# An embedding tower on one core: whole layer parts between the gram pieces, and a scratch write behind every gather

## The chip, the core and the metric

The kernel is one program on one NeuronCore of a Trainium2 chip. The metric is the device time of one execution in microseconds; lower is better. TensorE (PE in the profile) does the matmuls and loads its weights (PEld) beside them; VectorE is DVE, ScalarE is ACT, GpSimd is POOL, SyncE is SP. The engines run their own instruction streams and meet only through semaphores, which count up.

## The reference, cut to what matters

For 2048 samples, 26 tables are looked up (one row of 128 numbers each), all 27 features of a sample (dense and 26 rows) are multiplied with each other, and a tower of three layers follows:

```python
e = jnp.stack([tbl_0[ids[:, 0]], ..., tbl_25[ids[:, 25]]], axis=1)
combined = jnp.concatenate([dense[:, None, :], e], axis=1)             # 2048 x 27 x 128
interactions = jnp.einsum('bfd,bgd->bfg', combined, combined)
z = jnp.concatenate([dense, interactions[:, TRIU_I, TRIU_J]], axis=1)
h = jnp.concatenate([z, dense], axis=1)
h = jnp.maximum(h @ W_top1 + b_top1, 0.0)                              # 607 -> 512
h = jnp.maximum(h @ W_top2 + b_top2, 0.0)                              # 512 -> 256
y = h @ W_top3                                                         # 256 -> 1
```

## The kernel before

The 2048 samples are 16 tiles of 128; two tiles are a pair, and the layers run on pairs (256 columns). Features come in two ways.

- **Gathered.** 16 tables are gathered by GpSimd with one indirect DMA for each table and tile, so 256 gathers (L328), into `emb`, which has room for three tiles (`SLOTS`). TensorE turns them with the identity, four features at a time (`flip`, L346, groups k = 0 to 3), into the PSUM banks `flip_ps`, and ScalarE copies each group to `feats` (L544).
- **Looked up.** The 10 small tables stay in SBUF, split into `hi` and `lo`. VectorE compares the ids of the pair with row numbers and writes `marks` (L580: 86 of 256 columns a pair, 688 in all), and TensorE multiplies `hi` and `lo` with them (L364, `look_up`). ScalarE copies the results (L622) and counts them in `s_found`. Each half table looked up raises `s_looked`.

`gram` (L386) multiplies the 27 features of each sample with themselves, a tile in 8 pieces (`PIECES`), each 32 instructions here. It needs all groups of its tile copied, and VectorE's transposes of the tile before to have emptied `gram_ps`. VectorE transposes the result (L558) and unrolls it (L566, together `lay_out`), `pair_rows` turns it (L397), ScalarE copies it to `xT` (L642). `layer(i, q)` for q = 0 to 3 is the first layer (L412, L415: four matmuls a q), for q = 4 and 5 the second (L421: four each), `third_layer` the third (L430: two). ScalarE's `activate` (L649) follows each. Each fp32 matmul shows as two instructions.

**Order on TensorE.** A turn of the loop is: look-ups of pair i (with the flips of the even tile in it for i below 3, and the pair rows of the tile before); then `even_gram(i)`, the gram pieces of tile 2i with the flips of tile 2i + 1 and layers 0 to 3 of pair i - 1 between them; then `odd_gram(i)`, the pieces of tile 2i + 1 with the flips of tile 2i + 2, layers 4 and 5 and the third layer. Before, `parts` cut a layer into pieces of one to three of its matmuls, set by hand between the gram pieces. The last pair has no `odd_gram`: there the gram pieces of the last tile run in one go, then layers 4 and 5 of pair 6, and then the last pair's layers. The order of `flip` groups and look-ups on the PSUM banks (`turns`) is not touched. ScalarE's stream has the same work in the order in which TensorE raises the counts.

**Order on GpSimd.** GpSimd does only the gathers (apart from four writes of constants at the start). From tile 3 on, a group waits until the flips of the tile three before have emptied its room (`s_flip`). A gather also waits for a place in TensorE's work (`pace`): `places_of(i)` lists TensorE's steps of a pair with a length each (1.15 for a half table, 0.4 for a gram piece, 0.7 for a flip, 1.9 for a layer), and gather n of tile t is let go when TensorE has passed the place that lies `PACE_LEAD` = 0.7 pair before the gather's own share (16 t + n) / 32. The gathers with a due time at or below zero wait for no place. A gather that finds its waits satisfied goes at once.

**VectorE.** After `lay_out(2i)` it writes the marks of the next pair's first halves (`AHEAD`), as many as `marks` has room for (28 of the 86), without a wait that holds it; the rest follow `lay_out(2i + 1)` and each waits for the look-up that empties its room (`MARKS_BACK`).

```python
                    for f in features_in(k):
                        if pace(t, f - 1):
                            pool.wait_ge(*pace(t, f - 1))
                        nc.gpsimd.indirect_dma_start(
                            emb[:, v, (f - 1) * P:f * P], None, tables[order[f - 1]][:, :],
                            bass.IndirectOffsetOnAxis(ap=idx[:, t, order[f - 1]:order[f - 1] + 1], axis=0),
                        ).then_inc(s_emb[v][k], 16)
```

## Time and profile before

| | us |
|---|---|
| median of 3 executions (498.07 to 506.5) | 500.25 |
| the profiled execution's own time | 500.25 |
| its span, first to last instruction | 498.3 |
| TensorE busy with matmuls, with weight loads | 401.5, 336.5 |
| VectorE, ScalarE, GpSimd busy | 251.8, 136.5, 274.2 |
| mean granted TensorE clock, share of full | 0.908 |

Every row below is of the one profiled execution. "issue" as the cause of an idle time means that the profile shows nothing that ended it, "remote" that the count came with no instruction of this core beside it. A matmul's length overlaps the next one's start, so the distance of starts says what it costs. A gather's row is GpSimd's own work on it, without the transfer that follows.

### The profile page before, as it was taken

How to read it: one execution, taken by the hardware profiler on the slowest of the kernel's cores; microseconds unless marked ns; L12 is line 12 of the kernel's file. 1: busy time of each engine (PE TensorE's matmuls, PEld its weight loads, DVE VectorE, ACT ScalarE, POOL GpSimd, SP SyncE). 2: the span in 40 equal slices, each digit the busy share in tenths (PEclk: the TensorE clock that was granted, in tenths of full speed). 3: DMA queues.
4: the chain of work that ended last, by engine and by line, in shares of the span. 5: the costliest groups of instructions: out<-in, count | busy, mean ns of one | idle time of the engine just before them, and what ended most of it. 6: DMA issues, size and time to landing. Idle time of an engine off the chain costs nothing.

```text
span 498.3 us, 13947 instructions
## 1 busy us (share of the span) xinstructions
PE 401.5 (81%) x6192; PEld 336.5 (68%) x6192; DVE 251.8 (51%) x748; ACT 136.5 (27%) x195; POOL 274.2 (55%) x260
## 2 busy tenths in 40 slices
PE   1617855992889798989878988988888989799978
PEld 1516744992658785778656965778666976589766
DVE  4927831970077621677065922677064930878030
ACT  3306220230222422321331322321331322222422
POOL 6775754686446554766546654756457654652000
PEclk9956965798799799979998999988999899989999
DMA  7931431012111121121211121122211131111000
GB/s 274 373 109 34 135 104 31 18 52 76 29 39 44 34 91 38 31 65 44 90 39 34 46 94 39 29 63 69 68 29 45 37 100 34 37 38 28 3 3 1
DMA packets 13677, 31.72 MB, mean 64 GB/s; under 512 B 5301, under 2 KB 6205, under 8 KB 13618
## 3 DMA queue, kind: packets, MB, share of 16 engines
q0 software_dynamic: 8192, 16.79, 12.8%
q1 hardware_dynamic: 5426, 14.04, 7.9%
q8 instruction: 49, 0.80, 0.6%
q14 instruction: 10, 0.08, 0.0%
HBM read 30.81 MB, written 0.01 MB: 62 GB/s over the span
## 4 chain that ended last, share of the span: by engine, by line
PE 41%; another core or an unknown queue 26%; DVE 21%; issue 10%; ACT 1%; DMA 1%; SPq 0%
PE flip_ps L364 18%; DVE marks L580 17%; PE gram_ps L386 8%; PE flip_ps L346 4%; PE mlp_ps L421 4%; PE mlp_ps L412 4%; DVE lo L588 2%; DVE dots L558 1%; PE mlp_ps L430 1%; PE pairs_ps L397 1%; DMA feats<-small_rows 1%; PE mlp_ps L415 1%; ACT feats L622 1%; DVE pair_dots L566 0%
## 5 line engine op out<-in xcount | busy, mean ns | idle before, releaser
L328 POOL DMA_INDIRECT emb<-tbl,idx x256 | 274.0, 1070 | 179.4 <-issue 50.0
L580 DVE TENSOR_SCALAR marks<-id_cols,row_no 125x256 fp32r<-125x256 int16 x688 | 201.8, 368 | 38.2 <-remote 23.5
L364 PE MATMUL flip_ps<-marks,hi 125*128 125x256 f32 x688 | 183.3, 302 | 26.4 <-issue 23.2
L364 PE MATMUL flip_ps<-marks,lo 125*128 125x256 f32 x688 | 180.0, 298 | 14.2 <-issue 13.9
L364 PEld LDWEIGHTS flip_ps<-marks,hi 125*128 125x128 f32 x688 | 141.2, 205 | 33.6 <-issue 30.0
L364 PEld LDWEIGHTS flip_ps<-marks,lo 125*128 125x128 f32 x688 | 141.2, 205 | 18.5 <-issue 18.5
L558 DVE STREAM_TRANSPOSE dots<-gram_ps 128x864 f32<-128x864 f32 (+1 forms) x32 | 25.3, 828 | 183.7 <-remote 107.8
L386 PEld LDWEIGHTS gram_ps<-feats 128*27 128x27 f32 x4096 | 53.0, 111 | 90.1 <-issue 88.6
L386 PE MATMUL gram_ps<-feats 128*27 128x27 f32 x4096 | 69.8, 198 | 49.1 <-issue 37.3
L622 ACT COPY feats<-flip_ps 128x512 f32<-128x512 f32 x40 | 46.3, 1157 | 179.1 <-PE flip_ps L364 88.3
L544 ACT COPY feats<-flip_ps 128x512 f32<-128x512 f32 x64 | 45.1, 723 | 98.9 <-PE flip_ps L346 75.7
L412 PE MATMUL mlp_ps<-xT,w1p_sb 117*128 117x256 f32 x192 | 55.7, 404 | 0.5 <-ACT y_sb L657 0.5
L346 PE MATMUL flip_ps<-ident,emb 128*128 128x128 f32 x256 | 44.6, 304 | 4.7 <-ACT feats L622 4.3
L412 PEld LDWEIGHTS mlp_ps<-xT,w1p_sb 117*128 117x128 f32 x192 | 33.8, 197 | 4.5 <-ACT xT L642 1.0
L421 PE MATMUL mlp_ps<-hT,w_sb 128*128 128x256 f32 x128 | 34.9, 388 | 0.0
L346 PEld LDWEIGHTS flip_ps<-ident,emb 128*128 128x128 f32 x256 | 29.6, 150 | 7.8 <-ACT feats L622 5.1
L649 ACT ACTIVATE hT<-mlp_ps,b_sb 128x256 f32<-128x256 f32 x48 | 22.7, 474 | 40.7 <-PE mlp_ps L415 24.7
L421 PEld LDWEIGHTS mlp_ps<-hT,w_sb 128*128 128x128 f32 x128 | 21.9, 190 | 2.1
L415 PE MATMUL mlp_ps<-dense_sb,w1d_sb 128*128 128x256 f32 x64 | 19.8, 391 | 0.0
L642 ACT COPY xT<-pairs_ps 117x384 f32<-117x384 f32 x16 | 8.3, 518 | 18.2 <-PE pairs_ps L397 18.2
L566 DVE COPY pair_dots<-dots 128x351 f32<-128x351 f32 x16 | 12.5, 781 | 0.5
L415 PEld LDWEIGHTS mlp_ps<-dense_sb,w1d_sb 128*128 128x128 f32 x64 | 11.1, 191 | 1.2
(23 smaller groups left out, 65.1 us busy)
## 6 DMA issues: line engine op xcount, KB each, us to landing
id_cols<-ids_in_pairs SPq DMA_DIRECT2D x7, 640.0 KB
emb<-tbl,idx POOLq DMA_INDIRECT x256
feats<-small_rows SPq DMA_DIRECT2D x5, 512.0 KB, 5.5
dense_sb<-dense_columns SPq DMA_DIRECT2D x4, 256.0 KB
w1p_sb<-w_pairs SPq DMA_DIRECT2D x1, 702.0 KB
hT<-small_rows SPq DMA_DIRECT2D x1, 640.0 KB
w1p_sb<-small_rows SPq DMA_DIRECT2D x1, 640.0 KB
dots<-small_rows SPq DMA_DIRECT2D x1, 640.0 KB
```

The lines of the kernel that those rows point to most:

```text
L328: nc.gpsimd.indirect_dma_start(emb[:, v, (f - 1) * P:f * P], None, tables[order[f - 1]][:, :], bass.IndirectOffsetOnAxis(ap=idx[:, t, orde ...
L346: last = nc.tensor.transpose(flip_ps[:, m % FLIP_BANKS, (f - 1) % GROUP, :], emb[:, v, (f - 1) * P:f * P], ident[:, :])
L364: last = nc.tensor.matmul(flip_ps[:, m % FLIP_BANKS, 2 * (s % 2):2 * (s % 2) + 2, :], part[s][0:R[s], half * x + c, :], marks[0:R[s], MARK ...
L386: last = nc.tensor.matmul(gram_ps[QUAD * j:QUAD * j + F, n, 0:F], row, row, start=True, stop=True)
L412: last = nc.tensor.matmul(bank, w1p_sb[0:CHUNK, c, q * P:(q + 1) * P], xT[0:CHUNK, c, :, :], start=(c == 0), stop=False)
L415: last = nc.tensor.matmul(bank, w1d_sb[:, q * P:(q + 1) * P], dense_sb[:, i % DENSE_PAIRS, :], start=False, stop=True)
L421: last = nc.tensor.matmul(bank, w2_sb[:, c, (q - H1C) * P:(q - H1C + 1) * P], h1T[:, c, :], start=(c == 0), stop=(c == H1C - 1))
L544: copy(feats[:, u, :, 1 + GROUP * k:1 + GROUP * k + n], flip_ps[:, m % FLIP_BANKS, 0:n, :].rearrange("d f p -> d p f")).then_inc(s_kept[u], 1)
L558: nc.vector.transpose(dots[:, g0 * QUAD:(g0 + n) * QUAD].rearrange("p (g f) -> p g f", f=QUAD), gram_ps[:, :, 0:n].rearrange("p n g -> p g ...
L580: last = nc.vector.tensor_scalar(marks[0:R[s], MARKS_AT[h] + c, :], id_cols[0:R[s], s, :], row_no[0:R[s], s, half * x + c:half * x + c + 1 ...
L622: nc.scalar.copy(feats[:, :, :, f:f + n].rearrange("d u p f -> d f u p"), flip_ps[:, m % FLIP_BANKS, 0:2 * n, :].rearrange("d (f u) p -> d ...
L649: nc.scalar.activation(h[:, c, :], mlp_ps[:, q % 2, 0:2 * P], ACT.Relu, bias=b[:, c:c + 1]).then_inc(s_act, 1)
```

## The change

`PAUSE` = 192: behind every gather GpSimd writes zeros to a scratch tile `pause` of 128 partitions x 192 fp32 columns, and every gather but the first waits for the write behind the gather before it. On TensorE the layers are no longer cut: layer 0 stands ahead of the even tile's gram pieces as before, layers 1 to 3 whole behind its second, fourth and sixth, layer 4 ahead of the odd tile's first piece, layer 5 and the third layer between later pieces; flips and `pair_rows` of the odd tile move by a piece or two. In the last pair layer 4 of the pair before moves ahead of the last tile's gram pieces. `places_of` and ScalarE's order follow.

```diff
--- before.py
+++ after.py
@@ -20,6 +20,7 @@
 SLOTS = 3
 EARLY = 3
 PACE_LEAD = 0.7
+PAUSE = 192
 PIECES = 8
 FLIP_BANKS = 3
 MARK_CHUNKS = 28
@@ -80,7 +81,7 @@
     MARKS_BACK = [min(back for back in range(1, HALVES + 1) if marks_meet((h - back) % HALVES, h))
                   for h in range(HALVES)]
     AHEAD = max(h for h in range(1, HALVES + 1) if sum(SIZES[:h]) <= MARK_CHUNKS)
-    assert CHUNKS == 3 and H1C == 4 and H2C == 2 and GROUPS == 4
+    assert H1C == GROUPS == 4 and H2C == 2 and PIECES == 2 * GROUPS
 
     ctx = ExitStack()
     with ctx:
@@ -102,6 +103,7 @@
         id_cols = sb("id_cols", [P, LOOKED_UP, 2 * P], mybir.dt.int16)
         marks = sb("marks", [P, MARK_CHUNKS, 2 * P], fp32r)
         ident = sb("ident", [P, P])
+        pause = sb("pause", [P, PAUSE])
         feats = sb("feats", [P, 2, P, FEAT_PITCH])
         dots = sb("dots", [P, G_EXT * QUAD])
         pair_dots = sb("pair_dots", [P, F, HALF])
@@ -142,6 +144,7 @@
         mlp_ps = pb("mlp_ps", [P, 2, BANK])
 
         s_idx = [sem("first_idx_loaded"), sem("idx_loaded")]
+        s_paused = sem("pauses_over")
         s_ident = sem("ident_loaded")
         s_weights = sem("weights_loaded")
         s_w1_parts = sem("w1_dense_parts_loaded")
@@ -226,13 +229,12 @@
 
             even, odd, following = 2 * i, 2 * i + 1, 2 * i + 2
             places = [looks(h) for h in range(HALVES)] + part_of_layers(0)
-            places += [piece(even, 0)] + flips(odd, 0) + [piece(even, 1), piece(even, 2)] + flips(odd, 1)
-            places += part_of_layers(1) + [piece(even, 3), piece(even, 4)] + flips(odd, 2) + [piece(even, 5)]
-            places += part_of_layers(2) + [piece(even, 6)] + flips(odd, 3) + [piece(even, 7)] + part_of_layers(3)
-            places += [piece(odd, 0)] + flips(following, 0) + [piece(odd, 1)] + part_of_layers(4)
-            places += [piece(odd, 2)] + flips(following, 1) + [piece(odd, 3), piece(odd, 4)] + flips(following, 2)
-            places += part_of_layers(5) + [piece(odd, 5), piece(odd, 6)] + flips(following, 3)
-            return places + [piece(odd, 7)] + part_of_layers(6)
+            for k in range(GROUPS):
+                places += [piece(even, 2 * k)] + flips(odd, k) + [piece(even, 2 * k + 1)] + part_of_layers(k + 1)
+            places += [piece(odd, 0)] + flips(following, 0) + [piece(odd, 1)] + flips(following, 1)
+            places += [piece(odd, 2), piece(odd, 3)] + part_of_layers(H1C + 1) + [piece(odd, 4)]
+            places += flips(following, 2) + [piece(odd, 5)] + flips(following, 3) + [piece(odd, 6)]
+            return places + part_of_layers(H1C + H2C) + [piece(odd, 7)]
 
         reached = []
         for i in range(pairs):
@@ -325,10 +327,15 @@
                         if pace(t, f - 1):
 
                             pool.wait_ge(*pace(t, f - 1))
+                        if (t, f) != (0, 1):
+
+                            pool.wait_ge(s_paused, GATHERED * t + f - 1)
                         nc.gpsimd.indirect_dma_start(
                             emb[:, v, (f - 1) * P:f * P], None, tables[order[f - 1]][:, :],
                             bass.IndirectOffsetOnAxis(ap=idx[:, t, order[f - 1]:order[f - 1] + 1], axis=0),
                         ).then_inc(s_emb[v][k], 16)
+
+                        nc.gpsimd.memset(pause[:, :], 0.0).then_inc(s_paused, 1)
 
         @block.tensor
         def _(pe):
@@ -398,39 +405,37 @@
                                                ident[:, :])
                 last.then_inc(s_pairs, 1)
 
-            def layer(i, q, parts=range(4)):
+            def layer(i, q):
 
                 bank = mlp_ps[:, q % 2, 0:2 * P]
-                if q == 0 and 0 in parts:
+                if q == 0:
 
                     pe.wait_ge(s_xT, 2 * i + 2)
-                if q != 1 and (i or q) and 0 in parts:
+                if q != 1 and (i or q):
 
                     pe.wait_ge(s_act, STEPS * i + max(q - 1, 0))
-                for c in parts:
-                    if q < H1C and c < CHUNKS:
-                        last = nc.tensor.matmul(bank, w1p_sb[0:CHUNK, c, q * P:(q + 1) * P],
-                                                xT[0:CHUNK, c, :, :], start=(c == 0), stop=False)
-                    elif q < H1C:
-                        last = nc.tensor.matmul(bank, w1d_sb[:, q * P:(q + 1) * P],
-                                                dense_sb[:, i % DENSE_PAIRS, :], start=False, stop=True)
-                    else:
+                if q < H1C:
+                    for c in range(CHUNKS):
+                        nc.tensor.matmul(bank, w1p_sb[0:CHUNK, c, q * P:(q + 1) * P],
+                                         xT[0:CHUNK, c, :, :], start=(c == 0), stop=False)
+                    last = nc.tensor.matmul(bank, w1d_sb[:, q * P:(q + 1) * P],
+                                            dense_sb[:, i % DENSE_PAIRS, :], start=False, stop=True)
+                else:
+                    for c in range(H1C):
                         if q == H1C:
 
                             pe.wait_ge(s_act, STEPS * i + c + 1)
                         last = nc.tensor.matmul(bank, w2_sb[:, c, (q - H1C) * P:(q - H1C + 1) * P],
                                                 h1T[:, c, :], start=(c == 0), stop=(c == H1C - 1))
-                if 3 in parts:
-                    last.then_inc(s_mm, 1)
-
-            def third_layer(i, parts=range(H2C)):
-                for c in parts:
+                last.then_inc(s_mm, 1)
+
+            def third_layer(i):
+                for c in range(H2C):
 
                     pe.wait_ge(s_act, STEPS * i + H1C + c + 1)
                     last = nc.tensor.matmul(mlp_ps[0:1, 0, 0:2 * P], w3_sb[:, c:c + 1], h2T[:, c, :],
                                             start=(c == 0), stop=(c == H2C - 1))
-                if H2C - 1 in parts:
-                    last.then_inc(s_mm, 1)
+                last.then_inc(s_mm, 1)
 
             def looking_up(i, groups=range(LOOK_GROUPS)):
                 for k in groups:
@@ -449,27 +454,12 @@
 
 
                 layer(i - 1, 0)
-                gram(2 * i, 0)
-                flip(2 * i + 1, 0)
-                layer(i - 1, 1, range(0, 1))
-                gram(2 * i, 1)
-                layer(i - 1, 1, range(1, 3))
-                gram(2 * i, 2)
-                flip(2 * i + 1, 1)
-                layer(i - 1, 1, range(3, 4))
-                gram(2 * i, 3)
-                layer(i - 1, 2, range(0, 2))
-                gram(2 * i, 4)
-                flip(2 * i + 1, 2)
-                layer(i - 1, 2, range(2, 3))
-                gram(2 * i, 5)
-                layer(i - 1, 2, range(3, 4))
-                layer(i - 1, 3, range(0, 1))
-                gram(2 * i, 6)
-                flip(2 * i + 1, 3)
-                layer(i - 1, 3, range(1, 2))
-                gram(2 * i, 7)
-                layer(i - 1, 3, range(2, 4))
+                for k in range(GROUPS):
+                    gram(2 * i, 2 * k)
+                    flip(2 * i + 1, k)
+                    gram(2 * i, 2 * k + 1)
+                    if k + 1 < H1C:
+                        layer(i - 1, k + 1)
 
             def odd_gram(i):
 
@@ -478,27 +468,22 @@
                     if i + 1 >= EARLY:
                         flip(2 * i + 2, k)
 
-                layer(i - 1, 4, range(0, 2))
+                layer(i - 1, H1C)
                 gram(2 * i + 1, 0)
                 next_flip(0)
-                layer(i - 1, 4, range(2, 3))
                 gram(2 * i + 1, 1)
+                next_flip(1)
+                gram(2 * i + 1, 2)
                 pair_rows(2 * i)
-                layer(i - 1, 4, range(3, 4))
-                gram(2 * i + 1, 2)
-                next_flip(1)
-                layer(i - 1, 5, range(0, 1))
                 gram(2 * i + 1, 3)
-                layer(i - 1, 5, range(1, 3))
+                layer(i - 1, H1C + 1)
                 gram(2 * i + 1, 4)
                 next_flip(2)
-                layer(i - 1, 5, range(3, 4))
                 gram(2 * i + 1, 5)
-                third_layer(i - 1, range(0, 1))
+                next_flip(3)
                 gram(2 * i + 1, 6)
-                next_flip(3)
+                third_layer(i - 1)
                 gram(2 * i + 1, 7)
-                third_layer(i - 1, range(1, 2))
 
             pe.wait_ge(s_zeroed, 1)
             last = pairs - 1
@@ -525,12 +510,12 @@
                     odd_gram(i)
 
 
+            layer(last - 1, H1C)
             for part in range(PIECES):
                 gram(tiles - 1, part)
                 if part == 3:
                     pair_rows(tiles - 2)
-            layer(last - 1, 4)
-            layer(last - 1, 5)
+            layer(last - 1, H1C + 1)
             pair_rows(tiles - 1)
             third_layer(last - 1)
             for q in range(H1C + H2C):
@@ -692,26 +677,20 @@
                     continue
                 if i == 1:
                     act.wait_ge(s_weights, 16 * 5)
-                activate(i - 1, range(0, 1))
-                keep_all(2 * i + 1, range(0, 2))
-                activate(i - 1, range(1, 2))
-                keep_all(2 * i + 1, range(2, 3))
-                activate(i - 1, range(2, 3))
-                keep_all(2 * i + 1, range(3, GROUPS))
-                activate(i - 1, range(3, H1C))
+                for k in range(GROUPS):
+                    activate(i - 1, range(k, k + 1))
+                    keep_all(2 * i + 1, range(k, k + 1))
+                activate(i - 1, range(H1C, H1C + 1))
                 if i + 1 < pairs:
                     if i + 1 >= EARLY:
-                        keep_all(2 * i + 2, range(0, 1))
+                        keep_all(2 * i + 2, range(0, 2))
                     keep_pairs(2 * i)
-                    activate(i - 1, range(H1C, H1C + 1))
-                    if i + 1 >= EARLY:
-                        keep_all(2 * i + 2, range(1, 3))
                     activate(i - 1, range(H1C + 1, H1C + H2C))
                     if i + 1 >= EARLY:
-                        keep_all(2 * i + 2, range(3, GROUPS))
+                        keep_all(2 * i + 2, range(2, GROUPS))
                     keep_y(i - 1)
             keep_pairs(tiles - 2)
-            activate(pairs - 2, range(H1C, H1C + H2C))
+            activate(pairs - 2, range(H1C + 1, H1C + H2C))
             keep_pairs(tiles - 1)
             keep_y(pairs - 2)
             activate(pairs - 1, range(H1C + H2C))
```

## Rows read from the trace of the kernel before

**Rows 1.** The page: busy time of each engine; the chain that ended last.

```profile
PE 401.5 (81%) x6192; PEld 336.5 (68%) x6192; DVE 251.8 (51%) x748; ACT 136.5 (27%) x195; POOL 274.2 (55%) x260
...
PE 41%; another core or an unknown queue 26%; DVE 21%; issue 10%; ACT 1%; DMA 1%; SPq 0%
```

**Rows 2.** Windows, look-ups of pairs 2 to 7: length, PE, PEld, DVE, ACT, POOL, clock, DMA.

```profile
151.73:181.52 29.79, 25.89 (x192) 25.08 (x193) 19.58 (x61) 8.47 (x11) 16.86 (x18) 0.89 0.21 63
208.11:236.75 28.64, 25.72 (x177) 24.10 (x177) 19.71 (x61) 5.91 (x8) 18.39 (x20) 0.88 0.21 54
269.54:291.28 21.74, 21.68 (x175) 21.20 (x176) 19.85 (x61) 5.97 (x7) 13.85 (x15) 0.98 0.19 49
319.80:349.10 29.30, 25.47 (x177) 24.21 (x177) 19.78 (x61) 5.90 (x8) 18.08 (x20) 0.88 0.25 66
377.26:404.52 27.26, 23.71 (x176) 22.82 (x176) 19.73 (x61) 5.93 (x8) 17.10 (x19) 0.94 0.19 47
438.92:460.78 21.86, 21.86 (x177) 21.78 (x176) 19.23 (x61) 5.95 (x7) 9.53 (x10) 0.95 0.13 34
```

**Rows 3.** Timeline, 121 to 126 us: start, length, instruction, idle time before it.

```profile
121.34 0.94 POOL L328 DMA_INDIRECT emb<-tbl,idx  x1 [0.30 <-issue]
...
124.03 1.08 ACT L622 COPY feats<-flip_ps 128x512 f32<-128x512 f32 x1 [13.87 <-remote]
...
125.22 0.58 PE L386 MATMUL gram_ps<-feats 128*27 128x27 f32 x29 [9.84 <-issue]
```

**Rows 4.** Timeline, 214 to 218 us.

```profile
214.76 0.94 POOL L328 DMA_INDIRECT emb<-tbl,idx  x1 [0.30 <-issue]
...
217.24 8.83 DVE L580 TENSOR_SCALAR marks<-id_cols,row_no 125x256 fp32r<-125x256 int16 x29 [3.10 <-remote]
```

**Rows 5.** Timeline, 307 to 311 us: the change from even to odd tile.

```profile
307.00 0.95 POOL L328 DMA_INDIRECT emb<-tbl,idx  x1 [0.30 <-issue]
...
308.64 1.58 DVE L558 STREAM_TRANSPOSE dots<-gram_ps 128x864 f32<-128x864 f32 x2 [18.71 <-remote]
...
308.88 0.94 POOL L328 DMA_INDIRECT emb<-tbl,idx  x1 [0.93 <-remote]
...
310.37 0.42 PE L386 MATMUL gram_ps<-feats 128*27 128x27 f32 x32 [1.55 <-DVE dots L558]
```

**Rows 6.** The page's groups: the gathers and the marks.

```profile
L328 POOL DMA_INDIRECT emb<-tbl,idx x256 | 274.0, 1070 | 179.4 <-issue 50.0
L580 DVE TENSOR_SCALAR marks<-id_cols,row_no 125x256 fp32r<-125x256 int16 x688 | 201.8, 368 | 38.2 <-remote 23.5
```

**Rows 7.** The chain in order of time: two waits before pair 1.

```profile
29.55 11.02 another core or an unknown queue
...
61.77 4.35 issue
```

**Rows 8.** The gathers' line: durations in ns, first and last start.

```profile
L328 POOL DMA_INDIRECT emb<-tbl,idx x256: 938/944/12512, 2.7 to 452.9; - x128
```

**Rows 9.** Timeline of GpSimd, first 6 us: writes of one column.

```profile
0.30 0.11 POOL L726 MEMSET const-bfloat16-1.0<- 128x1 bf16 x1
0.33 0.12 POOL L726 MEMSET const-uint8-127<- 128x1 uint8 x1
```

**Rows 10.** Timeline, 310 to 319 us: a gather beside a run of marks.

```profile
310.96 7.57 DVE L580 TENSOR_SCALAR marks<-id_cols,row_no 125x256 fp32r<-125x256 int16 x28
...
313.37 5.29 POOL L328 DMA_INDIRECT emb<-tbl,idx  x1 [1.24 <-PE gram_ps L386]
```

**Rows 11.** Timeline of TensorE, 471 to 475 us: the last flip, the last tile.

```profile
471.31 0.66 PE L346 MATMUL flip_ps<-ident,emb 128*128 128x128 f32 x4
...
474.58 1.31 PE L386 MATMUL gram_ps<-feats 128*27 128x27 f32 x128 [0.77 <-DVE dots L558]
```

**Rows 12.** Timeline of TensorE, 291 to 293 us: layer 0 in one piece.

```profile
291.28 1.46 PE L412 MATMUL mlp_ps<-xT,w1p_sb 117*128 117x256 f32 x6
292.58 0.60 PE L415 MATMUL mlp_ps<-dense_sb,w1d_sb 128*128 128x256 f32 x2
```

## The prediction, made before the changed kernel ran

> **What bounds the kernel now.** The page comes first: no engine fills the span, TensorE has 81%, VectorE 51%, GpSimd 55%, and of the chain of work that ended last 26% is "another core or an unknown queue", on a program of one core, so time in which a count arrived that the profile can't place [rows 1]. So I looked for where such time lies. The windows by stage give it. The stages in which a pair's rows are looked up (172 matmuls and their weight loads each) take, from pair 2 on, 29.8, 28.6, 21.7, 29.3, 27.3 and 21.9 us [rows 2]. Two of them need 21.8 us and TensorE hardly pauses; four need 5.5 to 8.0 us more for the same instructions, and their granted clock is 0.88 to 0.94 instead of 0.95 to 0.98. The order of time in one bad place says why [rows 3]. ScalarE, which waits for nothing but TensorE's count of look-ups, waited 13.87 us and began its copy at 124.03; TensorE, which had ended those look-ups and layer 0 behind them, and waits for the copy, stood 9.84 us until 125.22. In between only GpSimd worked: gathers back to back, the last from 121.34 to 122.28. The same in pair 3: the last of a row of gathers, 0.30 us apart, ends at 215.70, and VectorE learns of TensorE's look-ups at 217.24 [rows 4]. And small: a gather runs from 307.00 to 307.95, VectorE learns of the last gram at 308.64, 0.69 us after it, and TensorE pays 1.55 us at the next tile's first gram [rows 5]. My reading: counts from TensorE get through badly while gathers follow each other 0.30 us apart, and come 0.7 us after the end of the last one when it stands nearly alone, and 1.5 or 1.7 us after it behind a long row. Of GpSimd's idle time 50.0 us is such 0.30 us [rows 6], so it is the usual case. That is a correlation in one trace, not a shown cause.
>
> **Part 1, the pause.** It adds 256 writes on GpSimd (128 partitions x 192) and 255 waits for them. Behind the waiting gather stand all later gathers; behind these TensorE's flips, and nothing else.
>
> What it can give, if the counts get through: stages 2, 3, 5 and 6 fall to 21.8 us: 29.79 + 28.64 + 29.30 + 27.26 - 4 x 21.8 = 27.8 us [rows 2]. The stop of 9.84 us goes [rows 3]. At six changes from even to odd tile 1.0 of the 1.55 us, the rest being the transposes themselves: 6 us [rows 5]. At the start the chain has waits of 11.02 and 4.35 us of the same kind [rows 7]; table loads are near, so I take 8 of the 15.4. Together 51.6 us; both ends: nothing, and 59 us. With all of it and nothing paid the span would be 498.3 - 51.6 = 446.7 us.
>
> What it costs: the rhythm of a gather. Now it is 0.944 + 0.30 = 1.25 us [rows 4, 8]. A write of one column shows 0.11 to 0.12 us here, and two of them start 0.03 us apart, so a write does not pay the 0.30 [rows 9]. For the other 191 columns the nearest row is VectorE's marks, 28 of 256 columns in 7.57 us: 192 of them in 0.20 us at most, as each one's start is in it [rows 10]. I take 0.17, so 0.28 us for the write. After a wait a gather starts 0.24 us behind the engine that learned of the same count at 308.64 [rows 5]; I put 0.30 for this, and 0.08 for the start of the write: 0.94 + 0.28 + 0.30 + 0.08 = 1.60 us. Lowest: 1.25 us, if the write hides under the dispatch of the next gather. Highest: 0.94 + 0.30 + 0.28 + 0.30 + 0.27 (one mark in front of the write) = 2.09 us. I take 1.60, since the rows of a write and of a wait are both near it.
>
> The Trainium skill ("GPSIMD Engine Reference", section 3.1) has 1.03 cycles an element, at 1.2 GHz, for short loops bound by the port; by it 192 elements would be an estimated 0.165 us and the rhythm about as above. No run here shows it.
>
> Is 1.60 us hidden? A pair has 32 gathers. From the start of stage 2 to that of stage 7 five pairs take 438.92 - 151.73 = 287.2 us, 57.4 each [rows 2]; with 27.8 + 5 us gone 50.9 each. 32 x 1.60 = 51.2 us, and on top come gathers that stretch: 274.0 - 256 x 0.944 = 32.3 us over the run [rows 6, 8]. One took 5.29 us, from 313.37 to 318.66, and the 28 marks that VectorE runs without a wait ended at 318.53 [rows 10]. The lead of 0.7 pair shifts gathers and makes none cheaper. So GpSimd, now at 55%, becomes the bound, and the sum goes over it: first gather 2.7 [rows 8] + 256 x 1.60 = 409.6 + 32.3 stretched + 1.5 to land (about what lies between a gather's end and the release in [rows 4]), then what stands behind the last flip: 498.3 - 471.31 = 27.0 [rows 11]. Span: 473.1 us. The pace waits at the start add nothing: the first 22 or so have none, and GpSimd is behind its due times from the first pair.
>
> **Part 2, whole layer parts.** Same matmuls, other order. A pair's layers now stand in 16 pieces between the others' work, then in 7. Six instructions of a layer in one piece show 1.46 us, two 0.60 [rows 12]: three pieces cost 1.80, so a cut (1.80 - 1.46) / 2 = 0.17 us at most. Nine cuts less are 1.5 us a pair for TensorE, 9 in all, worth nothing where gathers are the bound. Against it: ScalarE's copies of flips now stand behind whole layers' activations, and layer 4's last matmul waits for the activation of layer 3, with only two gram pieces and a flip between; half a microsecond a pair. Bounds: -9 and +3 us; taken 0, as GpSimd covers it. The cover of the transposes at the change of tile stays four matmul pairs. At the end layer 4 of pair 6 moves in front of the last tile's grams, where TensorE waited 0.77 us for VectorE [rows 11]: 0.8 us off. Pace values change places by a piece or two, some us of a lead near 40 (0.7 x 57.4): nothing.
>
> **Sum.** 473.1 - 0.8 = 472.3 us of span; the execution has 1.95 us around its span (500.25 against 498.3), so 474 us. It was 500.25, which is also the median of the three runs shown.
>
> **Rivals.** (a) Gathers aren't the bound: the write hides and the rhythm is under 1.50 us. Then TensorE and VectorE set the time: 446.7 + 1.95 = 449 us. For it: writes start 0.03 us apart. Against: a wait is added to every gather. (b) The pause does not do what I read into it: the counts come late for another reason (a DMA in flight takes 1.5 us to land whatever stands behind it), and gathers still meet them. Then the stages stay and GpSimd keeps up as long as 32 x 1.60 + 4 is under 57.4, which holds just: 500 - 3 (part of part 2) = 497 us. (c) Slower: GpSimd's rhythm above the break-even. Each 0.01 us costs 2.56 us, so 500.25 is met at 1.60 + 26.2 / 256 = 1.70 us. At 1.80 us (the write pays its own 0.30 dispatch in part, or its own count comes late as TensorE's do) it is 474 + 51 = 525 us. For it: back-to-back gathers never get under 0.30 us; against: the rows of writes. (d) The write and the marks get in each other's way. Marks run 201.8 us of the span [rows 6], 40%, so some 104 writes fall among them; if each holds VectorE for 0.28 us, that is 29 us, of which I let half reach the end, since GpSimd is already the bound: 474 + 15 = 489 us. The rows show that a gather is held by marks; they don't show marks held.
>
> The Trainium skill ("SBUF — State Buffer", section "Who interferes with whom") states (d) as a rule: VectorE in a two-port mode and GpSimd lock each other out of one port pair for a whole instruction. The held gather agrees; whether the marks run in that mode no row says.
>
> **Chances.** Forecast (counts get through, rhythm 1.53 to 1.66 us, 456 to 490 us) 0.38; (a) 0.14; (b) 0.18; (c) 0.20; (d) 0.10. About 2% is what a measurement of this kernel can tell from no change, so 490.2 and 510.3 us are the borders. Faster: 0.38 + 0.14 + most of (d) = 0.60; within: (b) and edges of (c) and (d), 0.20; slower: 0.20. The range reaches from (a), 449 us, to a rhythm of 1.76 us, 515 us, and leaves out the worse part of (c). The forecast's own range is 456 to 490.
>
> **What would show it.** Right: stages of look-ups at 22 us or with TensorE waiting for gathers rather than for a count; no ScalarE wait like 13.87 us; gathers at least 1.5 us apart; GpSimd's idle time before a gather ended by its own write. The write's row near 0.28 us. Wrong: waits of 4 us and more for look-ups in four stages as before (then (b)); gathers 1.75 us apart or more and flips late (then (c)); marks well above 0.27 us each with TensorE waiting for them (then (d)); flips never late (then (a)).

## The result: the changed kernel takes 11.6% longer

The changed kernel takes 556.57 us (median of 12 runs, 555.81 to 556.99); the kernel before, on the same chips, 505.42 us (12 runs, 494.74 to 512.59). The ratio is 1.116, 95% interval 1.112 to 1.120. Some executions of the kernel before are in a slower state, over 1.5% above its fastest, and the ratios leave these out, which is why 1.116 is more than the 1.101 of the two medians. The forecast was 474 us, the range 449 to 515. The time is outside it, on the side of rival (c). The execution shown below took 556.45 us, its span 554.7 us.

The page after, where [rows 1, 6] stood: busy time, the chain, the groups of the gathers, the writes, the marks and the flips.

```profile
PE 401.4 (72%) x6192; PEld 340.6 (61%) x6192; DVE 255.2 (46%) x748; ACT 138.7 (25%) x195; POOL 327.6 (59%) x516
...
PE 42%; POOL 24%; issue 18%; DMA 7%; DVE 7%; POOLq 0%; ACT 0%; SPq 0%
...
L333 POOL DMA_INDIRECT emb<-tbl,idx x256 | 253.9, 992 | 193.5 <-POOL pause L338 145.3
L565 DVE TENSOR_SCALAR marks<-id_cols,row_no 125x256 fp32r<-125x256 int16 x688 | 205.6, 375 | 18.1 <-PE flip_ps L371 13.0
...
L353 PE MATMUL flip_ps<-ident,emb 128*128 128x128 f32 x256 | 47.8, 319 | 113.0 <-DMA emb<-tbl,idx 110.4
...
L338 POOL MEMSET pause<- 128x192 f32 x256 | 73.4, 287 | 0.2
```

All that TensorE computes costs what it did (401.4 us of matmuls for 401.5). The 26% of the chain that nothing could place are gone. In their place stands GpSimd with 24% and the landing of gathers with 7%. A flip is now what waits: 110.4 us for a gather's data.

The windows of the look-ups of pairs 2 to 7, against [rows 2] (same columns):

```profile
138.50:170.50 32.00, 24.76 (x196) 24.32 (x191) 20.49 (x65) 8.16 (x11) 19.54 (x33) 0.89 0.19 55
227.00:248.70 21.70, 21.70 (x176) 21.35 (x176) 19.46 (x61) 5.69 (x7) 13.51 (x22) 0.97 0.19 46
293.50:315.50 22.00, 21.87 (x183) 20.97 (x175) 19.46 (x61) 5.81 (x7) 13.79 (x22) 1.00 0.13 34
358.40:379.70 21.30, 21.30 (x183) 20.94 (x175) 18.78 (x61) 5.89 (x7) 13.93 (x16) 1.00 0.14 37
429.20:451.00 21.80, 21.77 (x179) 21.13 (x175) 19.43 (x61) 5.71 (x7) 13.65 (x22) 0.99 0.13 34
494.00:516.00 22.00, 21.88 (x176) 21.16 (x176) 19.42 (x61) 5.66 (x7) 13.78 (x22) 0.98 0.12 31
```

From pair 3 on every one takes 21.3 to 22.0 us, where the forecast had 21.8. The gain that the pause was to bring is there. But the windows begin 64.8 to 88.5 us apart, where the forecast had a pair at 51 and the kernel before at 57.4. Why, the timeline of GpSimd shows, at the start and at 200 us:

```profile
4.28 0.95 POOL L333 DMA_INDIRECT emb<-tbl,idx  x1 [0.27 <-POOL pause L338]
5.23 0.27 POOL L338 MEMSET pause<- 128x192 f32 x1
5.77 0.95 POOL L333 DMA_INDIRECT emb<-tbl,idx  x1 [0.27 <-POOL pause L338]
...
42.56 0.96 POOL L333 DMA_INDIRECT emb<-tbl,idx  x1 [0.27 <-POOL pause L338]
43.52 0.27 POOL L338 MEMSET pause<- 128x192 f32 x1
44.56 0.95 POOL L333 DMA_INDIRECT emb<-tbl,idx  x1 [0.77 <-PE flip_ps L371]
...
204.71 0.95 POOL L333 DMA_INDIRECT emb<-tbl,idx  x1 [0.77 <-POOL pause L338]
205.66 0.27 POOL L338 MEMSET pause<- 128x192 f32 x1
206.73 0.95 POOL L333 DMA_INDIRECT emb<-tbl,idx  x1 [0.80 <-POOL pause L338]
```

At first gathers start 1.49 us apart: 0.95 of gather, 0.27 of write, and 0.27 between the write's end and the next gather. From 44.56 us on that gap is 0.77 to 0.80 us and the distance 2.0 us. Counted over the run, 229 of the 255 gaps behind a write are of this long kind, 22 are short, 4 are longer. The first 22 or so gathers have no pace wait; those behind them have two waits: for the pace, and behind it for the write. The waits, by what ended them:

```profile
ACT feats L529 <- PE flip_ps L353: 153.3, 50, 7.9
POOL emb L333 <- POOL pause L338: 145.3, 200, 0.8
...
PE flip_ps L353 <- DMA emb<-tbl,idx: 110.4, 25, 7.2
```

200 waits of 0.7 us on average for GpSimd's own write, and 25 of 4.4 us of TensorE for a gather. No engine waits for a count that can't be placed. In the kernel before ScalarE, VectorE and GpSimd all had such waits, the longest these (sum, number, longest, in us):

```profile
DVE dots L558 <- remote: 107.8, 8, 20.2
ACT feats L622 <- remote: 80.4, 11, 21.1
```

Such a wait is not all lateness, since it holds the time in which TensorE was still at work. The copy at 124.03 us [rows 3] waited 13.87 us, of which 10.4 lie behind the end of the last look-up of its pair, at 113.6 us.

### The profile page after: what moved, and what is told of

Same layout as the page of the kernel before. It is cut to its first block, busy times and chain, and to the rows that moved or that the text cites. A ratio compares the mean times of both kernels' runs of the same rounds, so it can differ in the third digit from the quotient of the medians.

```text
span 554.7 us, 14384 instructions
## 1 busy us (share of the span) xinstructions
PE 401.4 (72%) x6192; PEld 340.6 (61%) x6192; DVE 255.2 (46%) x748; ACT 138.7 (25%) x195; POOL 327.6 (59%) x516
## 3 DMA queue, kind: packets, MB, share of 16 engines
q0 software_dynamic: 8192, 16.79, 11.6%
## 4 chain that ended last, share of the span: by engine, by line
PE 42%; POOL 24%; issue 18%; DMA 7%; DVE 7%; POOLq 0%; ACT 0%; SPq 0%
PE flip_ps L371 26%; POOL emb L333 19%; DMA emb<-tbl,idx 6%; POOL pause L338 6%; DVE marks L565 5%; PE gram_ps L393 4%; PE flip_ps L353 4%; PE mlp_ps L419 3%; PE mlp_ps L436 2%; PE mlp_ps L428 2%; DVE lo L573 2%; DMA feats<-small_rows 1%; PE mlp_ps L421 1%; PE pairs_ps L404 1%; POOLq L332 0%
## 5 line engine op out<-in xcount | busy, mean ns | idle before, releaser
L333 POOL DMA_INDIRECT emb<-tbl,idx x256 | 253.9, 992 | 193.5 <-POOL pause L338 145.3
L565 DVE TENSOR_SCALAR marks<-id_cols,row_no 125x256 fp32r<-125x256 int16 x688 | 205.6, 375 | 18.1 <-PE flip_ps L371 13.0
L371 PE MATMUL flip_ps<-marks,hi 125*128 125x256 f32 x688 | 177.1, 296 | 18.6 <-DVE marks L565 18.3
L371 PE MATMUL flip_ps<-marks,lo 125*128 125x256 f32 x688 | 171.2, 288 | 0.0
L371 PEld LDWEIGHTS flip_ps<-marks,hi 125*128 125x128 f32 x688 | 135.6, 197 | 24.0 <-issue 19.9
L371 PEld LDWEIGHTS flip_ps<-marks,lo 125*128 125x128 f32 x688 | 135.5, 197 | 0.0
L353 PE MATMUL flip_ps<-ident,emb 128*128 128x128 f32 x256 | 47.8, 319 | 113.0 <-DMA emb<-tbl,idx 110.4
L393 PE MATMUL gram_ps<-feats 128*27 128x27 f32 x4096 | 66.0, 201 | 18.0 <-issue 13.5
L338 POOL MEMSET pause<- 128x192 f32 x256 | 73.4, 287 | 0.2
L419 PE MATMUL mlp_ps<-xT,w1p_sb 117*128 117x256 f32 x192 | 51.5, 407 | 0.5 <-ACT y_sb L642 0.5
L428 PEld LDWEIGHTS mlp_ps<-hT,w_sb 128*128 128x128 f32 x128 | 27.7, 227 | 6.2 <-issue 1.3
```

What stands on the lines that cost most here:

```text
L333: nc.gpsimd.indirect_dma_start(emb[:, v, (f - 1) * P:f * P], None, tables[order[f - 1]][:, :], bass.IndirectOffsetOnAxis(ap=idx[:, t, orde ...
L338: nc.gpsimd.memset(pause[:, :], 0.0).then_inc(s_paused, 1)
L353: last = nc.tensor.transpose(flip_ps[:, m % FLIP_BANKS, (f - 1) % GROUP, :], emb[:, v, (f - 1) * P:f * P], ident[:, :])
L371: last = nc.tensor.matmul(flip_ps[:, m % FLIP_BANKS, 2 * (s % 2):2 * (s % 2) + 2, :], part[s][0:R[s], half * x + c, :], marks[0:R[s], MARK ...
L393: last = nc.tensor.matmul(gram_ps[QUAD * j:QUAD * j + F, n, 0:F], row, row, start=True, stop=True)
L419: nc.tensor.matmul(bank, w1p_sb[0:CHUNK, c, q * P:(q + 1) * P], xT[0:CHUNK, c, :, :], start=(c == 0), stop=False)
```

## The experiments

e1 to e4, e5 to e8 and e9 to e12 are three groups, each measured beside executions of the kernel before, whose medians there were 504.9, 503.9 and 501.1 us. Ratios are against these executions. "Stages" are the look-ups of pairs 3 to 7. "Rhythm" is the distance of the starts of gathers in a row where nothing lengthens them; beside marks it is up to 0.19 us more, as the write takes longer. "Stretch" is the gathers' busy time over 256 x 0.944 us, the median gather of the kernel before. The kernel before itself has stages of 21.7 to 29.3 us and a stretch of 32.

| kernel | gaps in front of the gather | rhythm | stages | stretch | median us | ratio, 95% interval |
|---|---|---|---|---|---|---|
| changed | 0.77 | 2.0 | 21.3 to 22.0 | 12 | 556.6 | 1.116 (1.112 to 1.120) |
| e1_layers_only | 0.30, no write | 1.25 | 23.8 to 28.4 | 33 | 495.8 | none taken |
| e2_pause_only | 0.77 | 2.0 | 21.5 to 22.4 | 10 | 552.8 | 1.100 (1.089 to 1.112) |
| e3_waits_on_write | 0.27 | 1.49 | 21.2 to 22.3 | 7 | 483.5 | 0.963 (0.950 to 0.976) |
| e4_wait_one_back | 0.17 | 1.39 | 23.6 to 24.5 | 20 | 486.1 | 0.969 (0.956 to 0.982) |
| e5_one_column | 0.27 | 1.33 | 22.4 to 27.9 | 40 | 501.3 | 0.990 (0.983 to 0.997) |
| e6_two_writes | 0.27 | 1.69 | 25.7 to 27.0 | 8 | 511.3 | 1.013 (1.005 to 1.021) |
| e7_write_per_group | 0.27, one in four | 1.25 | 25.0 to 27.6 | 59 | 515.4 | none taken |
| e8_cut_layers | 0.27 | 1.49 | 20.8 to 21.8 | 8 | 490.2 | 0.964 (0.953 to 0.975) |
| e9_pause_wait_first | 0.27 | 1.50 | 21.2 to 25.0 | 9 | 493.0 | 0.988 (0.986 to 0.991) |
| e10_pace_per_group | 0.27 mostly | 1.50 | 21.6 to 24.5 | 13 | 518.6 | 1.040 (1.036 to 1.044) |
| e11_96_columns | 0.27 | 1.41 | 22.3 to 23.8 | 9 | 485.4 | 0.973 (0.965 to 0.982) |
| e12_320_columns | 0.27 | 1.60 | 23.7 to 27.7 | 5 | 502.9 | 1.010 (1.003 to 1.018) |

**Each part alone.** e1 is the changed kernel without the scratch tile, the write and its wait. e2 is the kernel before with them added:

```
+            if (t, f) != (0, 1):
+                pool.wait_ge(s_paused, GATHERED * t + f - 1)
             nc.gpsimd.indirect_dma_start(...)
+            nc.gpsimd.memset(pause[:, :], 0.0).then_inc(s_paused, 1)
```

> The new order of layers and flips alone, no write and no wait. My theory (T): the slowdown is GpSimd's rhythm of 2.0 us a gather, so this runs as the kernel before does, 485 to 508 us, with gathers 1.25 us apart in rows. Rival L (whole layers hold up flips and copies): 520 us or more. The counts of TensorE should come late again as before (ScalarE waits over 4 us in look-up stages).

> The kernel before with the write and the wait alone, layers cut as before. T: gathers 2.0 us apart once they have a pace wait too, 550 to 560 us. Rival L: 505 to 530 us.

The layers alone give 495.8 us, 1.8% under the kernel before, with no interval, as the four executions lie between 484.1 and 499.3 us. None is near 556, so the layers are not where the 51 us come from. The stages stay uneven, and the waits for a count that can't be placed are there as before, the longest again 21 us:

```profile
ACT feats L599 <- remote: 70.9, 9, 21.0
```

The pause alone gives 552.8 us. It is the whole of the loss.

**The waits moved onto the write (e3).** The changed kernel with the write in front of the gather, and every other wait of the gather on the write:

```
-            if pace(t, f - 1): pool.wait_ge(*pace(t, f - 1))
-            pool.wait_ge(s_paused, GATHERED * t + f - 1)
+            if pace(t, f - 1): pool.wait_ge(*pace(t, f - 1))
+            nc.gpsimd.memset(pause[:, :], 0.0).then_inc(s_paused, 1)
+            pool.wait_ge(s_paused, n)
             nc.gpsimd.indirect_dma_start(...)
-            nc.gpsimd.memset(pause[:, :], 0.0).then_inc(s_paused, 1)
```

> The changed kernel, but the waits for TensorE's places and flips stand on the write in front of a gather, and the gather waits for its write alone. T says that the second wait of a gather costs 0.5 us each (0.77 instead of 0.27 us from write to gather), so the rhythm falls to 1.5 to 1.6 us and the time to 455 to 485 us. Rival W (the write itself, or its meeting with marks, is what slows GpSimd): 540 us or more. Rival N: the 0.5 us is of any wait that stands in front of GpSimd work, so it moves to the write: about 556 us.

**The wait taken one write earlier (e4).** Two scratch tiles in turn; gather n waits for the write before the last, which is long over. The number of waits stays:

```
-                pool.wait_ge(s_paused, GATHERED * t + f - 1)
+                pool.wait_ge(s_paused, n - 1)
...
-            nc.gpsimd.memset(pause[:, :], 0.0)...
+            nc.gpsimd.memset(pause[:, n % ROOMS, :], 0.0)...
```

> The changed kernel with two scratch rooms: each gather waits for the write before the last one, which is long over, so it keeps the same instructions and number of waits but waits for nothing new. If the 0.5 us is sequencer work that only shows once the wait is over (T), it hides now: rhythm 1.5 us, 460 to 490 us. If it is the price of a second wait whether met or not: rhythm 2.0 us, 550 to 560 us.

e3 takes 483.5 us, 73 us less than the changed kernel, with the same writes and the same 255 waits for them. Its timeline of GpSimd at 204 us has the short gap behind pace waits too:

```profile
203.27 0.26 POOL L332 MEMSET pause<- 128x192 f32 x1 [1.09 <-PE gram_ps L392]
203.79 0.95 POOL L334 DMA_INDIRECT emb<-tbl,idx  x1 [0.27 <-POOL pause L332]
204.74 0.27 POOL L332 MEMSET pause<- 128x192 f32 x1
205.29 0.95 POOL L334 DMA_INDIRECT emb<-tbl,idx  x1 [0.27 <-POOL pause L332]
```

and its windows for pairs 4 to 6 the short stages at full clock:

```profile
258.60:280.30 21.70, 21.49 (x179) 20.88 (x176) 20.29 (x61) 5.80 (x7) 17.74 (x29) 1.00 0.18 45
313.30:334.80 21.50, 21.31 (x181) 20.89 (x176) 20.08 (x61) 5.84 (x7) 16.62 (x28) 1.00 0.22 56
368.00:389.70 21.70, 21.51 (x178) 20.91 (x176) 20.28 (x61) 5.83 (x7) 17.71 (x29) 1.00 0.17 45
```

e4 has two waits on each gather, and no price for the second one: the write that is awaited is over, and the gap is 0.17 us.

```profile
50.76 0.28 POOL L339 MEMSET pause<- 128x192 f32 x1
51.20 0.95 POOL L334 DMA_INDIRECT emb<-tbl,idx  x1 [0.17 <-issue]
52.14 0.28 POOL L339 MEMSET pause<- 128x192 f32 x1
52.59 0.95 POOL L334 DMA_INDIRECT emb<-tbl,idx  x1 [0.17 <-issue]
```

In e3 236 of the 255 gaps are under 0.4 us, 17 are 0.42, and none is 0.77. So neither the write nor the number of waits by itself costs the 0.5 us. It is paid when a second wait stands on the gather and the write it waits for has only just ended.

**The order of the two waits (e9).** The changed kernel, two lines exchanged:

```
+            pool.wait_ge(s_paused, GATHERED * t + f - 1)
             if pace(t, f - 1): pool.wait_ge(*pace(t, f - 1))
-            pool.wait_ge(s_paused, GATHERED * t + f - 1)
```

> The changed kernel with the gather's wait for the write ahead of its wait on the pace; the same waits, in the other order. Theory (any gather that has two waits, of which one is released by the write just over, starts 0.5 us later, whichever comes first): rhythm 2.0 us, gap of 0.77 us behind the write, time 550 to 560. Rival (it is the place of the wait: the one that is released last must stand first, or last): gap 0.3 us, rhythm 1.5 us, time 480 to 490.

My theory, as I had put it, fell, and the rival held: 493.0 us, 64 less than the changed kernel, by the order of two waits. The timeline of GpSimd, at a place where the changed kernel has 0.77:

```profile
48.64 0.95 POOL L333 DMA_INDIRECT emb<-tbl,idx  x1 [0.27 <-issue]
49.59 0.27 POOL L338 MEMSET pause<- 128x192 f32 x1
50.13 0.95 POOL L333 DMA_INDIRECT emb<-tbl,idx  x1 [0.27 <-POOL pause L338]
51.09 0.27 POOL L338 MEMSET pause<- 128x192 f32 x1
51.63 0.95 POOL L333 DMA_INDIRECT emb<-tbl,idx  x1 [0.27 <-issue]
```

174 of 256 gaps are short now, for 22. Which ones stay long bears the rule out. From the fourth tile on the first gather of each group of four has one more wait, for the flips that free its slot, and it still stands ahead of the wait for the write: all 52 of these gaps are 0.76 us or longer, 40 of them 0.76. Of the other 156 gathers of these tiles, 128 have the short gap, and the other 28 start at scattered distances, 0.82 to 1.91 us behind the write, so none at the 0.77. The rule that fits e2, e3, e4 and e9: the wait for a write that has just ended costs 0.27 us where it comes first, and 0.77 us where another wait stands ahead of it on the same gather.

**Fewer pace waits (e10).** In the changed kernel the line becomes `if f == features_in(k)[0] and pace(t, f - 1):`.

> The changed kernel, in which the first gather of each group of four alone waits on the pace (64 gathers in place of nearly all); every gather still waits for the write. Theory (0.5 us for each gather with a second wait): gaps of 0.77 us in front of one gather in four and of 0.27 us in front of three, so rhythm (3 x 1.49 + 2.0) / 4 = 1.62 us on average, last gather near 440 us, time 482 to 494. Rival (the rhythm of 2.0 comes from the queue of the gathers and not from their waits): rhythm 2.0 us and time over 540.

The gaps came out as expected: from the fourth tile on, the first gather of a group has 0.76 us or more in all 52 cases, the others 0.27 in 154 of 156. The time didn't: 518.6 us. The last gather starts at 468.0 us, not 440, and VectorE has seven long waits for counts that can't be placed:

```profile
DVE dots L543 <- remote: 98.6, 7, 25.6
```

In e3 VectorE has one such wait, of 28.5 us. In e10 it starts up to 2.9 us behind the last gram piece of its tile, 21 us in all over the 16 tiles, in e3 6 us. With pace waits on one gather in four, gathers run in longer rows 1.5 us apart. That a row needs breaks besides the write would explain it; it was not tried by itself.

**How long the write has to be (e5, e11, e12, e6, e7).** All are e3 with another write: 1 column, 96, 320, two writes of 192, and one of 192 in front of each fourth gather alone.

> The kernel with the waits on the write (e3), with a write of 1 column in place of 192; the same count of writes and waits. Theory (it is the distance of the gathers that lets TensorE's counts through, and 192 columns only make the distance): the gathers' rhythm falls from 1.49 to about 1.25 to 1.33 us, the stages of look-ups rise from 21.5 us to 24 to 26 and the stretch of the gathers' rows rises above 15 us, so the time stands between the two kernels measured: 486 to 493. Rival (any write that a gather waits for is enough, since the wait empties GpSimd's pipe): the stages stay at 21.5 to 22.5 us and the time at 480 to 485.

> The kernel with the waits on the write (e3), with 96 columns for 192. The write would be 0.11 + 95/191 x 0.16 = 0.19 us and the rhythm 1.41 us. Theory (the distance between gathers decides, by degrees: 1.33 us gave 498 us and rows stretched by 40 us, 1.49 gave 481.5 and 7): stretch between 10 and 30 us, time 484 to 494. Rival (1.33 was one bad profile): 480 to 485, as 192 columns.

> The kernel with the waits on the write (e3), with 320 columns for 192. The write would be 0.11 + 319/191 x 0.16 = 0.38 us and the rhythm 1.60 us, the one that the prediction had taken for the changed kernel. Theory (the prediction's form was right and its rhythm wrong): last gather near 455 us, look-ups 21.5 to 23 us, time 478 to 492. Rival (the prediction's form was wrong too: already at 1.60 us the row of gathers bounds the kernel): last gather at 465 or later, first flips of a tile within 3 us of their gather, time 495 to 510.

> The kernel with the waits on the write (e3), with two writes of 192 columns ahead of each gather in place of one. Theory (above a rhythm of some 1.65 us the time is that of the row of gathers, whatever stretches the rhythm; the second wait itself does no other harm): rhythm 1.49 + 0.28 + 0 to 0.1 = 1.77 to 1.87 us, last gather at 4 + 255 x 1.82 + 15 for waits at the tiles' changes = 483, and with 34 behind it the span is 517 (505 to 530): past break-even, slower than before by 1 to 5%. Rival (the changed kernel's slowness is the double wait's own, not the rhythm's): the gathers are still ahead of the flips by over 5 us and the time stays under 495.

> The kernel with the waits on the write (e3), with a write in front of every fourth gather alone, the first of each group; three of four gathers follow the one before at 1.25 us. Theory (each gather that starts right behind another one holds the counts back): the stages of look-ups rise from 21.5 us to 24 to 26 us, stretch of the gathers' rows 15 to 28 us, time 486 to 493. Rival (one opening in four gathers lets all waiting counts through): stages 22 to 23 us, time 478 to 484, the best of all.

Shorter writes: at 1.33 us apart the gathers stretch by 40 us and e5 loses the gain (501.3, more than I had expected); at 1.41 us (e11) they stretch by 9 and the time is 485.4, within what can be told of e3. In e7, three of four gathers at 1.25 us stretch by 59 us, and its four executions, 503.1 to 520.9 us, have a median above that of no write at all; there is no interval for that, and neither theory had it. The gathers' groups of e5 and e7:

```profile
L334 POOL DMA_INDIRECT emb<-tbl,idx x256 | 282.1, 1102 | 79.7 <-POOL pause L332 41.1
```

```profile
L335 POOL DMA_INDIRECT emb<-tbl,idx x256 | 300.5, 1174 | 131.4 <-issue 47.2
```

Longer writes: e12 has the rhythm of my forecast, 1.60 us (1.65 beside marks), and takes 502.9 us, not 474. That is above my theory's range (478 to 492); it is in the range of the rival, but not by the rival's cause, as the gathers aren't late there: the last starts at 452.8 us, and flips start 7.7 us and more behind the start of the last gather that they need. The stages are long again, by another cause. A run of 58 marks, in e3 and then in e12:

```profile
315.80 17.77 DVE L564 TENSOR_SCALAR marks<-id_cols,row_no 125x256 fp32r<-125x256 int16 x58
```

```profile
326.37 22.93 DVE L564 TENSOR_SCALAR marks<-id_cols,row_no 125x256 fp32r<-125x256 int16 x58
```

and in e12's waits TensorE stands for the marks:

```profile
PE flip_ps L370 <- DVE marks L564: 37.8, 40, 11.3
```

A mark's row is 0.34 us long; in an undisturbed run the marks start 0.26 us apart. One that a write of 192 columns overlaps has a row of 0.41 us at the median in the changed kernel (194 of 688 marks); beside the write of 320 columns it has 0.53 us at the median, and a quarter of them 0.76. On average a mark's row is 375 ns in the changed kernel, 383 in e3, 455 in e12 and 456 in e6. That is rival (d), which 192 columns hardly wake and 320 do. 192 columns cost VectorE no more than the gathers 0.30 us apart had cost it: in the kernel before the same 58 marks took 17.74 us.

```profile
272.18 4.88 DVE L580 TENSOR_SCALAR marks<-id_cols,row_no 125x256 fp32r<-125x256 int16 x16
277.25 12.67 DVE L580 TENSOR_SCALAR marks<-id_cols,row_no 125x256 fp32r<-125x256 int16 x42 [0.19 <-PE flip_ps L364]
```

What one write costs VectorE is read from the starts of the marks, since their rows overlap. A write in a run meets two marks. With 192 columns these two distances are 0.33 and 0.34 us for 0.26 each, so the write puts the marks off by 0.14 us; writes of 1 and 96 columns do the same. With 320 columns they are 0.68 and 0.45 us, and the write puts them off by 0.60 us. The Trainium skill ("SBUF — State Buffer", section "Who interferes with whom") has VectorE in a two-port mode and GpSimd lock each other out for a whole instruction. The sizes here don't come out of that rule: the writes themselves last 0.31 and 0.42 us beside marks, so one costs VectorE less than its length and the other more. Why 320 columns cost four times what 192 do stays open.

e6 has both: marks of 456 ns, and a rhythm of 1.69 to 1.88 us with flips within 3 us of the start of their gather in five of the 16 tiles. Its 511.3 us lie in the range of the theory (505 to 530), but part of it is the marks.

**The layers under a pause that works (e8).** The kernel before, layers cut as they were, with e3's stream on GpSimd:

> The kernel before, with its layers cut as they were, and the write in front of each gather that carries the gather's other waits (the pause of e3). Theory (the two parts of the change add up, and the order of the layers is worth little): rhythm 1.49 us, stages of look-ups 21.5 to 22.5 us, time 483 to 490, within 1.5% of e3's 483.5. Rival (the whole layers are what makes use of the earlier counts): 492 to 502, near the kernel before.

490.2 us, ratio 0.964 (0.953 to 0.975; the two medians of that group give 0.973), for e3's 483.5, which belongs to another group, 0.963 (0.950 to 0.976). The order of the layers is worth nothing that these intervals can tell.

**Where the counts still come late.** e8 differs from the kernel before in the pause and its waits alone: the stages fall from 21.7 to 29.3 us to 20.8 to 21.8. But outside these stages counts that can't be placed remain at 1.49 us, in e3 above all those of flips, for which ScalarE waited 13 times, 57.0 us in all:

```profile
ACT feats L528 <- remote: 57.0, 13, 10.5
```

In e3 17 of ScalarE's 64 copies of flips start over 1 us after their flips are done and ScalarE is free, 4.6 us at most; in the kernel before it is 6, with 2.3 us at most. And short look-up stages alone don't make the time: e4 has them at 23.6 to 24.5 us and takes 486.1 us, as its stretches between them are shorter (some 147 us together, 164 in e3).

## Why the prediction was wrong

The mechanism that it stood on was right, and so was the way to the sum: gathers became the bound, and the time went over them. The step that failed is a term of the sum that was mis-sized, the rhythm of a gather, and in it the wait in front of a gather (0.30 us taken, 0.77 measured): "0.94 + 0.28 + 0.30 + 0.08 = 1.60 us". In the changed kernel's own rows the rhythm is 0.95 + 0.29 + 0.77 = 2.01 us for some 230 gathers and 0.95 + 0.29 + 0.27 = 1.51 for the rest.

- **The wait.** I read "After a wait a gather starts 0.24 us behind the engine that learned of the same count" from 308.64 and 308.88 [rows 5], a gather released by one wait, and put 0.30. Measured: 0.27 where the wait for the write stands alone or first, 0.77 behind another one. The forecast never asked how many waits the gather would have, though the pace wait was in the text two lines further. The trace of before had a sign of it: VectorE learns of a count at 217.24 us [rows 4], and the gather held by the same look-ups, which has two waits, starts at 217.97, 0.73 later; it is the first of a group, with a wait for the slot and one for the pace. The row was in view and not read. My highest bound, 2.09 us, held the 2.0 but got only a fifth of the chance, and the range ended at 1.76.
- **The write.** 0.28 us forecast, 0.27 to 0.31 found, 0.287 mean. The writes of 1, 96, 192 and 320 columns take 0.113, 0.193, 0.273 and 0.36 to 0.38 us where no mark meets them. From 1 to 192 that is 0.16 us for 191 columns, where I took 0.17. The figure of the Trainium skill ("GPSIMD Engine Reference", section 3.1) gave an estimated 0.165 us: the runs agree.
- **"0.08 for the start of the write".** It isn't there: the write follows the gather at once.
- **The other terms.** From the forecast's last flip (446.1 us) to the measured one (528.7) it is 82.6 us: the rhythm 2.01 x 230 + 1.51 x 25 = 500.1 for 409.6 (+90.4); the stretch 253.9 - 256 x 0.950 = 10.7 for 32.3 (-21.6), as writes break the rows; other waits in front of gathers, the rest of the way to the last at 520.3, +7.0; from the last gather to the last flip 8.4 for 1.5 (+6.9), as the last flips stand between the gram pieces; the first gather -0.1. Behind it, 26.0 for 26.2.
- **What the pause gives.** "Stages 2, 3, 5 and 6 fall to 21.8 us": true from pair 3 on, in the changed kernel, e2, e3 and e8. So the counts of TensorE's look-ups come late beside gathers 0.30 us apart and in time beside gathers 0.54 us apart with a write between; what was a correlation in one trace is shown by the kernel before against e8, which differ in the pause and its waits alone. What it saves in the end is less than the 51.6 us: 3.6 to 3.7% in e8 and e3, some 18 of 500.
- **Part 2.** Taken as 0 with 0.8 us off at the end, bounds -9 and +3. e3 against e8 shows no difference that can be told; e1's 1.8% stands without an interval. Not contradicted.
- **Rival (c)** held. Its break-even of 1.70 us is too high for a pause that holds up the marks: e12, at 1.60 to 1.65 us, already takes what the kernel before does. Its reason, that "the write pays its own 0.30 dispatch in part, or its own count comes late", was half right: the count of the write is late for the gather by 0.5 us, but as the second of two waits, not because of the write. **(d)** is small at 192 columns (205.6 us of marks for 201.8) and real at 320. **(a)** and **(b)** fell: flips wait for gathers, and stages shorten.
- **The forecast's form.** e12 tests "1.60 us gives 474". It fails when the 1.60 us come from a longer write. Made of 192 columns and a shorter wait, e3's 1.49 us gave 483.5; my rival (a) had 449 for that. So even with the right rhythm the forecast for the gain was too good by 34 us, of which the largest part shown is this: the five stretches between the windows of [rows 2] took 26.6, 32.8, 28.5, 28.2 and 34.4 us, 150.5 together, and the same five in e3 take 164. There the pause saved nothing and 13.6 us of its gain went back, where I had counted 6 us off at the changes of tile. Late counts of flips are a likely part of it, but what bounds these stretches I had not asked, and no run settles it.

What stays open: why a second wait that ends last costs 0.5 us (only that it does, and in which order, is shown); why e10 is 35 us slower than e3 at the same rhythm; why gathers stretch so much more at 1.33 us than at 1.41.

## What to carry to other kernels

Before a wait is added to an instruction, count the waits it has already. On GpSimd's gathers the wait for a write just over should come first (e9), or the other waits should stand on the write ahead (e3), or the wait should be for something long over (e4): three ways to save the same 0.5 us on up to 230 gathers. A repeated cost on an engine at 55% becomes the bound with no warning in the busy shares, so work out the break-even distance and look for the row that exceeds it, also in the stream of before. And a filler that spaces out one engine has a length of its own: here 96 to 192 columns gain 3 to 4%, 1 column gains 1% at most, and 320 gain nothing.

## What the runs showed of the hardware

- The same two waits in front of a gather cost 0.27 or 0.77 us by their order alone: 556.6 against 493.0 us for the whole kernel.
- Counts of TensorE's work can reach other engines microseconds late while gathers run 0.30 us apart (10.4 us in the kernel before, for the last look-up of pair 1). When 0.54 us and a write lie between gathers they come in time in the stages of look-ups from pair 3 on (e3, e8), but counts of flips are still up to 4.6 us late elsewhere in e3.
- A write of 1, 96 or 192 columns on GpSimd that falls into a run of VectorE's marks puts the marks off by 0.14 us, one of 320 columns by 0.60 us (starts of marks in e5, e11, the changed kernel and e12).
- With gathers 1.49 us apart and more, the look-ups of pairs 3 to 7 ran at a granted clock of 0.99 to 1.00 in e3, 1.00 being the upper level, 2.4 GHz; with the stops of before they had 0.88 to 0.98 [rows 2]. The changed kernel, whose TensorE stands waiting for gathers between the stages, has 0.877 over the run, e3 0.933.
